# Flamingo-style two-layer kernel, first layer: the query stays in PSUM for VectorE's score products, GpSimd makes one group of four score products and adds the halves of six value products

**Trace summary.** One profiled execution on the slowest core, in us unless ns is written; L12 is line 12 of the kernel. 1 busy time (PEld: TensorE's weight loads), 2 busy tenths in 40 slices (PEclk: granted clock), 3 DMA queues, 4 the chain that ended last, 5 costly groups with the idle time before them and its releaser, 6 DMA issues.

```text
span 948.1 us, 20540 instructions
## 1 busy us (share of the span) xinstructions
PE 845.4 (89%) x7905; PEld 547.3 (58%) x7905; DVE 751.6 (79%) x1078; ACT 258.5 (27%) x469; POOL 242.1 (26%) x298
## 2 busy tenths in 40 slices
PE   5779999999999999999999896999999469999996
PEld 1455666566566556646556663777777355555552
DVE  5688888888988888888888756488884268888873
ACT  1121212112112121211212111445444224544451
POOL 2011011111111111111110124355662234444421
PEclk9799999999999999999999997999999869999999
DMA  6021011101101110110100033455553333323210
GB/s 234 1 67 68 14 55 66 55 11 66 66 0 66 66 45 21 66 33 0 33 22 1 12 129 95 155 162 160 169 160 133 119 91 88 109 89 100 89 44 34
DMA packets 32079, 71.04 MB, mean 75 GB/s; under 512 B 6128, under 2 KB 6256, under 8 KB 31792
## 3 DMA queue, kind: packets, MB, share of 16 engines
q1 hardware_dynamic: 25424, 49.88, 15.0%
q0 software_dynamic: 6320, 20.71, 7.7%
q10 hardware_dynamic: 304, 0.01, 0.0%
HBM read 49.88 MB, written 20.71 MB: 74 GB/s over the span
## 4 chain that ended last, share of the span: by engine, by line
PE 62%; DVE 23%; issue 6%; POOL 4%; ACT 2%; DMA 1%; DVEq 1%; POOLq 0%; ACTq 0%
PE ps L1148 57%; PE ps L1152 5%; DVE w_exp L786 4%; DVE w_exp L756 4%; DVE stats L717 3%; DVE X L1052 2%; POOL rstd L413 2%; POOL veps L410 2%; DVE X L796 1%; DVE X L792 1%; DVE work L734 1%; ACT w_exp L689 1%; DVE w_exp L1103 1%; DVE w_exp L1113 1%; DVE w_exp L1109 1%
## 5 line engine op out<-in xcount | busy, mean ns | idle before, releaser
L1148 PE MATMUL ps<-w_exp,work 128*32 128x256 f32 (+1 forms) x1494 | 204.5, 408 | 9.0 <-DVE w_exp L756 8.2
L786 DVE TENSOR_TENSOR w_exp<-ps,work 128x1024 f32<-128x1024 f32 x128 | 152.9, 1218 | 31.7 <-PE ps L1148 31.6
L1148 PE MATMUL ps<-w_exp,w_att 64*64 64x256 f32 (+1 forms) x2080 | 144.2, 391 | 11.4 <-ACT w_exp L689 11.4
L756 DVE TENSOR_TENSOR w_exp<-work 128x1024 f32<-128x1024 f32 (+1 forms) x96 | 146.5, 1569 | 5.2 <-ACT work L549 5.2
L1148 PEld LDWEIGHTS ps<-w_exp,work 128*32 128x32 f32 (+1 forms) x1494 | 112.9, 136 | 61.0 <-DVE w_exp L756 34.8
L1148 PEld LDWEIGHTS ps<-work,w_shared 128*128 128x128 f32 x1024 | 118.9, 195 | 12.7 <-issue 12.7
L1148 PE MATMUL ps<-work,w_shared 128*128 128x128 f32 x1024 | 125.1, 281 | 0.0
L1148 PE MATMUL ps<-work 32*128 32x256 f32 (+1 forms) x1152 | 91.8, 392 | 28.3 <-DVE w_exp L786 24.0
L410 POOL TENSOR_SCALAR veps<-mv 128x1 f32<-128x1 f32 x64 | 26.1, 407 | 353.0 <-DVE mv L722 353.0
L1148 PEld LDWEIGHTS ps<-w_exp,w_att 64*64 64x64 f32 (+1 forms) x2080 | 78.0, 135 | 59.1 <-issue 21.9
L1148 PEld LDWEIGHTS ps<-work 32*128 32x128 f32 (+1 forms) x1152 | 63.8, 188 | 72.1 <-issue 67.8
(11 more groups left out here) (147 smaller groups left out, 994.4 us busy)
## 6 DMA issues: line engine op xcount, KB each, us to landing
y_slots<-work SPq DMA_DIRECT2D x47, 256.0 KB, 2.3
ctx_t<-in_ctx SPq DMA_DIRECT2D x32, 256.0 KB, 2.6
w_exp<-in_w_gu SPq DMA_DIRECT2D x16, 512.0 KB, 3.7
X<-in_x SPq DMA_DIRECT2D x16, 256.0 KB, 4.0
w_exp<-in_w_dn SPq DMA_DIRECT2D x16, 256.0 KB, 4.2
x_rows<-work SPq DMA_DIRECT2D x16, 256.0 KB, 2.0
out<-w_exp SPq DMA_DIRECT2D x16, 256.0 KB, 2.0
w_shared<-in_w_sgu SPq DMA_DIRECT2D x1, 2048.0 KB, 9.1
```

Of the source, the lines that this page charges most:

```text
L756: dve.tensor_tensor(zr[slot][:, at * T:(at + nw) * T].rearrange("p (w t) -> p w t", w=nw), q.unsqueeze(1).broadcast_to([P, nw, T]), window ...
L786: dve.tensor_tensor(half_slot(n).rearrange("p (w c t) -> p c w t", w=GW, c=4), ps[:, bank:bank + 2, :].rearrange("p b (h w t) -> p (b h) w ...
L1148: return pe.matmul(out, lhsT, rhs, start=start, stop=stop, **kw)
```

**Starting point.**

| what | value |
|---|---|
| median time of 3 runs | 949.95 us |
| the profiled execution, its own time | 949.86 us |
| its span in the trace | 948.1 us |
| stretch from 60 to 560 us of the span: TensorE matmul busy | 467.95 us of 500 |
| the same stretch: VectorE busy | 434.53 us of 500 |
| the same stretch: GpSimd busy | 72.45 us of 500 |
| the same stretch: ScalarE busy | 92.49 us of 500 |
| the same stretch: granted TensorE clock | 1.00 of full speed |
| score products (L756), VectorE, 128x1024 or 128x2048 | 96, mean 1569 ns |
| value products (L786), VectorE, 128x1024 | 128, mean 1218 ns |
| copy of the query (L549), ScalarE, 128x512 | 0.69 us |

**Reference program.**

```python
x = x + tanh(g_xattn[0]) * _L0_xattn_ref(_layernorm(x), ctx, ...)
...
def _L0_xattn_ref(x, cond, Wq, bq, Wk, bk, Wv, bv, Wo, bo):     # 8 heads of 8 channels, window 16
    q = Wq x + bq;  k = Wk cond + bk;  v = Wv cond + bv          # over the 64 channels
    k, v = padded by 8 and 7 along T
    dots[h,t,w] = sum_d q[h,d,t] * k[h,d,t+w] * scale
    attn = softmax(dots, over w)
    out[h,d,t] = sum_w attn[h,t,w] * v[h,d,t+w]
    return Wo out + bo
```

**Modification.** The projected query goes to bank 1 of PSUM instead of bank 6. VectorE's score products read it there and add the bias in the same instruction; they cover 12 of the 16 windows. The third group of four windows (windows 8 to 11) is multiplied by GpSimd, in four instructions of 512 elements, from the query's copy in SBUF. For the first six of eight value products of a tile GpSimd adds the second half of the product to the first, and the output projection of these steps has four matmuls in place of eight. TensorE's order changes with it: spreading is issued ahead of the output steps that are due, the next tile's query is projected ahead of output step 5, and the shared expert's first matmuls come behind the last score group. VectorE's small router operations go from between the value products to places ahead of them. GpSimd's turn starts with its score products and ends with the six additions.

```diff
--- before.py
+++ after.py
...
 CT = 64
 CHUNKS = T // CT
 STEPS, ROUNDS = 8, 4
-QK_STEPS = ((0, 0, 2, 0), (0, 2, 2, 2), (1, 0, 2, 4), (1, 2, 2, 6), (2, 0, 4, 8), (0, 0, 4, 12))
-QK_OF_GROUP = 2, 4, 5, 6
+QK_STEPS = ((0, 0, 2, 0), (0, 2, 2, 2), (1, 0, 2, 4), (1, 2, 2, 6), (0, 0, 4, 12))
+QK_OF_GROUP = 2, 4, 0, 5
+SLOT_OF_GROUP = 0, 1, 2, 0
+POOL_GROUP, POOL_SLOT = 2, 2
+QBANK = 1
 SBANK, RBANK, PB_BANKS = 4, 6, 6
 AV_SLOTS = (1, 0), (1, 1), (2, 0), (2, 1), (0, 0), (0, 1), (1, 0), (1, 1)
 GW = 4
 SLOT = GW * T
+PAIRED = 6
 A_LINKS = 3
 R_LINKS = 4
 LATE_EXPERTS = 4
...
                 experts_loaded stats_ready veps_ready rstd_ready a_normed b_normed normed
                 late_loaded
                 heads_done heads_turned spread_ready q_projected k_projected v_projected q_copied k_copied v_copied
-                qk_done d_done diff_read exp_done p_ready bc_done av_read w_done r_read xo2_ready x1_done
+                qk_done pool_qk_done d_done diff_read exp_done p_ready bc_done av_read pairs_added w_done r_read xo2_ready x1_done
                 x1_ready a_link x2_stored x2_turned x2T_ready logits_done logits_read r_link routed gated g_done u_done
                 tanh_done act_ready act_turned actT_ready down_done xffn_ready ffn_added
                 c_link tri_ready counted ranked slots_ready e1_done to_row_ready d_to_tile_ready p_to_tile_ready
...
                 pool.sem_clear(s.veps_ready)
                 pool.tensor_tensor(rstd[:, :], veps[:, :], consts[:, 0:1], ALU.pow).then_inc(s.rstd_ready, 1)
 
+            def add_pairs():
+                for n in range(PAIRED):
+                    z = half_slot(n)
+                    pool.wait_ge(s.av_read, n + 1)
+                    pool.tensor_tensor(z[:, 0:SLOT // 4], z[:, 0:SLOT // 4], z[:, SLOT // 4:SLOT // 2],
+                                       ALU.add).then_inc(s.pairs_added, 1)
             def add_ffn(i):
                 pool.wait_ge(s.xffn_ready, i + 1)
                 pool.tensor_tensor(X[:, bass.ds(i, 1), :], X[:, bass.ds(i, 1), :], xffn.unsqueeze(1),
...
                 pool.tensor_tensor(counts[:, bass.ds(i + 1, 1), :], counts[:, bass.ds(i + 1, 1), :],
                                    onehot[:, bass.ds(i, 1), 1, :], ALU.add).then_inc(s.counted, 1)
 
+            def multiply_windows(i):
+                z = zr[POOL_SLOT]
+                pool.wait_ge(s.q_copied, i + 1)
+                pool.wait_ge(s.k_copied, i + 1)
+                if later(i):
+                    pool.wait_ge(s.w_done, STEPS * i - 4)
+                for n in range(GW):
+                    at = POOL_GROUP * GW + n
+                    pool.tensor_tensor(z[:, n * T:(n + 1) * T], q, k_pad[:, at:at + T], ALU.mult).then_inc(s.pool_qk_done, 1)
             def turn(i, before2=True, before=True, after=True):
+                multiply_windows(i)
                 if before:
                     root()
+                if before2:
+                    pool.wait_ge(s.b_normed, i)
+                    add_ffn(i - 2)
                 if after:
                     root()
-                if before2:
-                    pool.wait_ge(s.bc_done, ROUNDS * i + 1)
-                    add_ffn(i - 2)
                 if before:
                     count(i - 1)
+                add_pairs()
 
             root()
             turn(0, before2=False, before=False)
...
 
             def copy_q(i):
                 sc.wait_ge(s.q_projected, i + 1)
-                sc.activation(q, ps[:, RBANK, :], ACT.Identity, bias=bias_att[:, 0:1]).then_inc(s.q_copied, 1)
+                sc.activation(q, ps[:, QBANK, :], ACT.Identity, bias=bias_att[:, 0:1]).then_inc(s.q_copied, 1)
 
             def copy_k(i):
                 sc.wait_ge(s.k_projected, i + 1)
...
                     dve.wait_ge(s.w_done, STEPS * i - 2)
                 if n == 2 and later(i):
                     dve.wait_ge(s.w_done, STEPS * i)
-                if n == 5:
+                if n == 4:
                     dve.wait_ge(s.d_done, 4 * i + 1)
-                dve.tensor_tensor(zr[slot][:, at * T:(at + nw) * T].rearrange("p (w t) -> p w t", w=nw),
-                                  q.unsqueeze(1).broadcast_to([P, nw, T]), windows(k_pad, w, nw, 1, T),
-                                  ALU.mult).then_inc(s.qk_done, 1)
+                dve.scalar_tensor_tensor(zr[slot][:, at * T:(at + nw) * T].rearrange("p (w t) -> p w t", w=nw),
+                                         ps[:, QBANK, :].unsqueeze(1).broadcast_to([P, nw, T]), bias_att[:, 0:1],
+                                         windows(k_pad, w, nw, 1, T), ALU.add, ALU.mult).then_inc(s.qk_done, 1)
 
             def scores_max(i):
                 dve.wait_ge(s.d_done, 4 * (i + 1))
...
                     finish_start(i + 1)
                 if before:
                     copy_logits(i - 1)
+                    top_logits(i - 1)
                 sum_exps(i)
                 if before:
                     gate_in(i - 1)
...
                 normalise_exps(i)
                 if before:
                     up_in(i - 1)
+                    top_experts(i - 1)
+                    expert_numbers(i - 1)
+                    mark_experts(i - 1)
                 for n in range(STEPS):
                     av(i, n)
-                    if before and n < 4:
-                        (top_logits, top_experts, expert_numbers, mark_experts)[n](i - 1)
 
             start(0)
             aggregate()
...
                 ins.then_inc(done, 1)
 
             def project_q(i):
                 pe.wait_ge(s.a_normed, i + 1)
-                if later(i, 2):
-                    pe.wait_ge(s.r_read, i - 1)
-                mm(ps[:, RBANK, :], w_att[:, 0, :], xn[:, :]).then_inc(s.q_projected, 1)
+                if later(i):
+                    pe.wait_ge(s.av_read, STEPS - 2)
+                mm(ps[:, QBANK, :], w_att[:, 0, :], xn[:, :]).then_inc(s.q_projected, 1)
 
             def project_k(i):
                 pe.wait_ge(s.ctx_loaded, 16 * (i + 1))
...
 
             def scores(i, g):
 
-                pe.wait_ge(s.qk_done, QK_OF_GROUP[g])
+                if g == POOL_GROUP:
+                    pe.wait_ge(s.pool_qk_done, GW)
+                    pe.sem_clear(s.pool_qk_done)
+                else:
+                    pe.wait_ge(s.qk_done, QK_OF_GROUP[g])
                 if g == 3:
                     pe.sem_clear(s.qk_done)
-                slot = zr[g % 3].rearrange("p (w t) -> p w t", w=GW)
+                slot = zr[SLOT_OF_GROUP[g]].rearrange("p (w t) -> p w t", w=GW)
                 for f in range(2):
                     for c in range(4):
                         at = (2 * c + f) * CT
...
             def out_step(n):
 
                 par = n % 2
-                for w in range(GW):
+                if n < PAIRED:
+                    pe.wait_ge(s.pairs_added, n + 1)
+                    if n == PAIRED - 1:
+                        pe.sem_clear(s.pairs_added)
+                else:
+                    pe.wait_ge(s.av_read, n + 1)
+                    if n == STEPS - 1:
+                        pe.sem_clear(s.av_read)
+                last_w = GW // 2 if n < PAIRED else GW
+                for w in range(last_w):
                     for r in range(2):
                         rows = slice(r * C, (r + 1) * C)
                         to = r if w % 2 == 0 else 1 - r
...
                 pe.sem_clear(s.p_ready)
                 spread_round(0)
                 if after:
-                    pe.wait_ge(s.q_copied, i + 2)
                     pe.wait_ge(s.k_copied, i + 2)
-                for n in range(STEPS):
-                    pe.wait_ge(s.av_read, n + 1)
-                    if n == STEPS - 1:
-                        pe.sem_clear(s.av_read)
-                    if n % 2 == 0 and n // 2 + 1 < ROUNDS:
-                        spread_round(n // 2 + 1)
-                    out_step(n)
+                for m in range(1, ROUNDS):
+                    pe.wait_ge(s.av_read, 2 * m - 1)
+                    spread_round(m)
+                    for n in ((0,), (1, 2), (3, 4, 5, 6, 7))[m - 1]:
+                        if n == PAIRED - 1 and after:
+                            project_q(i + 1)
+                        out_step(n)
 
             def turn_x2(i):
                 pe.wait_ge(s.b_normed, i + 1)
...
                     for f in range(4):
                         down(i - 2, f)
                 scores(i, 1)
+                scores(i, 2)
                 if before:
                     turn_x2(i - 1)
                 if after:
...
                 if before:
                     pe.wait_ge(s.v_copied, i + 1)
                     route(i - 1)
-                scores(i, 2)
-                if before:
-                    gate_up(i - 1, 0, 0)
                 scores(i, 3)
                 if before:
-                    for f in range(1, 4):
+                    for f in range(4):
                         gate_up(i - 1, 0, f)
                     for f in range(4):
```

(2 more changed lines are left out.)

**Forecast.** VectorE was taken to bound the first layer's loop. Terms of -2.2 - 1.3 + 0.4 + 0.9 gave -2.2 us a tile, -33 us over some 15 tiles: 917 us, 8 times in 10 between 906 and 937.

**Outcome.** Faster: a run takes 1.0% less time than it did.

The changed kernel takes 940.97 us (median of 4 runs, 934.71 to 943.38), the kernel before beside it 949.6 us. The ratio is 0.9897, with a 95% interval from 0.9872 to 0.9922: about 1% faster, roughly a quarter of what was forecast. The runs lie further apart than those of before, and they follow the mean granted TensorE clock of the run: 934.71 us at 0.954, 939.66 at 0.943, 943.38 at 0.940.

What follows compares the result with a forecast made beforehand.

Steps and rivals of the forecast that it cites:

- VectorE sets the period, and TensorE's matmuls follow its products: First layer's loop: VectorE sets the 33.53 us of a tile, with short waits inside it; TensorE's matmuls follow its products.
- gave back 0.4 us for TensorE: First layer's tile: the shared expert's matmuls now bunch behind the scores, costing 0.4 us a tile.
- Halving the output steps mostly keeps TensorE out of the way: TensorE's output steps, 0.98 us each: six halve, nearly 3 us a tile, which mostly keeps TensorE out of the way.
- The removed product brings 2.24 us: VectorE's score products: one of two 128x2048 products goes, about 2.24 us a tile; reading the query from PSUM costs no more.
- Early spreading and the moved router operations bring 1.3 us: Value products: early spreading removes waits of 0.23 and 0.61 us, router operations move into 0.84 us ahead; together about 1.3 us.
- The next score product waits 0.9 us for the query: End of the value products: the query's projection, 1.02 us, and its copy make the next score product wait about 0.9 us.
- GpSimd could slow down beside VectorE: Strongest opposing case: GpSimd's additions and products take some 1.9 us each, next score product 2.7 us later, about 958 us.

**Why the prediction was wrong.**

The prediction forecast 917 us, from 2.2 us less in each tile of the first layer. The kernel took 940.97 us against 949.6, and the tile fell by 0.31 us in the mean. The direction was right, the size was not. The main cause of the small gain has two parts. First, TensorE's clock: its granted clock fell to half behind its gaps between value products in 10 of 13 tiles, which made them 0.94 or 2.4 us longer; with six idle matmuls put into the largest gap, and nothing else changed, every tile from the second on had the full clock and took 32.27 us, and the kernel took 925.89 us. Second, TensorE's unbroken run of matmuls from the second score group to the next spreading round: it made VectorE wait 1.77 us in each tile at the maximum of the scores, which it reached earlier than before, against 0.30 us in the kernel before. Of the 1.9 us a tile that were missing, the clock took 0.95 and this wait 1.47; the forecast had no term for either. The smaller misses together brought 0.5 us back.

The steps, one by one, where "at full clock" means the tile of 32.27 us:

- *VectorE sets the period, and TensorE's matmuls follow its products.* This step failed. It holds for part of the tile only. VectorE leads from the value products to the first four score instructions; from the second score group on TensorE runs without a gap of its own for 13.8 us (321.39 to 335.21), and VectorE arrives 1.77 us early at the maximum of the scores, against 0.30 before. The forecast gave back 0.4 us for TensorE; the stretch from there to the value products did grow by 0.37 us (8.54 to 8.91), but the 1.47 us in front of it were missing. With the idle matmuls in place, taking the last score group forward on TensorE only moved the wait (1.33 us at the shared expert's gate, 0.33 us more at its second product; tile 32.57 us, 927.82 us). Leaving out 8 of the 32 matmuls of the gate and up projection as well, all from the gate, removed it (tile 30.78 us, 903.82 us); leaving them out of the up projection instead, behind the gate, left the 1.33 us as they were (tile 31.88 us, 918.11 us).
- *Halving the output steps mostly keeps TensorE out of the way.* Half right. Without GpSimd's additions the kernel took 972.6 us and the tile 34.84 us where the clock was 1.00, 2.57 us more. The longer output steps show in 1.56 us of it, between the first value product and the first score product; 0.86 us is one addition on VectorE, slower beside GpSimd, and not the work of these steps. What the step left out is that TensorE's clock depends on what it did before. The gap ahead of the second spreading round grew from 1.50 to 1.87 us, and the steps behind it, which had filled the time between VectorE's products, now leave gaps of 0.2 to 0.6 us. In the tile at 335.71 us the granted clock was 1.00 up to the second round and 0.50 behind it, and the third round took 2.09 us in place of 1.15. The Trainium skill (TensorE: Matmul & The Clock Gate, "Part 1: The HAM clock gate") says that a gate on TensorE's clock goes by how busy the engine has been recently, and that activity lifts it. By that rule, filler work should help, and the run with the six idle matmuls agrees with it: clock 1.00 in all tiles from the second on, 15 us saved. What else would keep the clock was not tried. In the run without additions the gap was 1.87 us too, and with 348 weight loads a tile in place of 300 the clock still fell in 5 of 13 tiles.
- *The removed product brings 2.24 us.* Nearly right: the six score products took 9.0 us from start to start of what follows, the five take 7.0, so 2.0 us; the rest is the price of the new instruction, which reads the query from PSUM and adds the bias (2.48 us for two of 1024 elements, 2.35 before; the two were not told apart). With VectorE making all sixteen windows again (and the idle matmuls in place) the tile grew by 1.85 us and the kernel took 954.31 us, since the score group with this product then waits 1.65 us and TensorE's run behind it starts that much later. So this part of the change pays, because the product stood ahead of the handover to TensorE.
- *Early spreading and the moved router operations bring 1.3 us.* The mechanism was right, the size too large: from the first value product to the end of the last the time fell from 10.78 to 9.90 us at full clock, so 0.88 us. At half clock the third spreading round is late and all of it is lost again (10.85 us).
- *The next score product waits 0.9 us for the query.* It waits 0.53 us. A wait of 0.75 us for GpSimd's reciprocal root is gone, which the forecast did not count: that gain is luck. The root's two small operations took 1.00 and 1.30 us beside score products with both operands in SBUF, and take 0.22 and 0.57 us beside products that read the query from PSUM.
- *GpSimd could slow down beside VectorE.* Its additions did not: 1.27 us each, as before. Of its four score products the last took 1.73 us, but nothing waits for it.

The account of a tile at full clock: -2.0 (products) - 0.75 (root) - 0.88 (value products) + 0.53 (query) + 0.37 (softmax and shared expert) + 1.47 (maximum of the scores) = -1.26 us, which is 32.27 against 33.53. The clock gives back 33.22 - 32.27 = 0.95 us of it, and -0.31 is left. Thirteen such tiles are 4.1 us; the last tile of the loop (34.99 us before, at a clock of 0.95; 32.20 after, at 1.00) brings 2.8, the start up to the second tile's maximum costs 0.6, and what is left behind the loop brings 1.4: together 7.6 us, the difference of the spans 948.1 and 940.5.

**What to carry to other kernels.**

Where two engines hand a loop to each other, write down for each stretch which of them runs without a gap, and count removed work only ahead of the handover; behind it, it can turn into a wait, as 1.47 us did here (no run took work from VectorE behind the handover alone, so this half is read from the timelines). Work that is taken from TensorE opens gaps, so look at the granted clock by tile before and after; a few idle matmuls in the largest gap were worth 1.6% here. When a wait has been moved away, look for where it comes back before calling its place the cause.

**What the runs showed that was not expected.**

A kernel became faster by adding matmuls: 12 more instructions of TensorE in a tile, 15 us less in the whole. The clock did not fall in every tile: the changed kernel's tiles lasted 33.21, 32.27 or 34.7 us with the same instructions in each.

In the run without additions the residual's addition on VectorE, two operands in SBUF, took 1.55 us in place of 0.69. In every tile of the loop it started about 0.27 us behind the last of GpSimd's score products. In the changed kernel it starts about 0.09 us ahead of that product, and there it is the product that is longer, 1.73 us. GpSimd's and VectorE's timelines, first of the changed kernel, then of the run without additions:

```profile
317.14 0.69 DVE L821 TENSOR_TENSOR X<-X,work 128x512 f32 x1
317.23 1.73 POOL L452 TENSOR_TENSOR w_exp<-work 128x512 f32<-128x512 f32 x1
```

```profile
332.30 1.27 POOL L452 TENSOR_TENSOR w_exp<-work 128x512 f32<-128x512 f32 x1
332.57 1.54 DVE L821 TENSOR_TENSOR X<-X,work 128x512 f32 x1 [0.28 <-ACT work L595]
```

So in these two kernels the one that starts second is lengthened; no run was made to test this alone. GpSimd's root in the kernel before fits it: with VectorE's score products from SBUF running since 319.87 us it took 1.30 us, and 0.57 us in the changed kernel.

```profile
321.32 1.30 POOL L413 TENSOR_TENSOR rstd<-veps,consts 128x1 f32<-128x1 f32 x1 [0.18 <-POOL veps L410]
```

```profile
319.57 0.57 POOL L417 TENSOR_TENSOR rstd<-veps,consts 128x1 f32<-128x1 f32 x1 [0.17 <-POOL veps L414]
```
